# A four-layer graph network on one core: edge records in another order, half-height attribute products, ungated gathers, count rows turned by DMA

### What is the reference?

```python
# third layer (edges: row = src, col = dst)
h = x @ W + b
agg = segment_sum(h[col], row)
deg = segment_sum(ones, row)
x += agg * where(deg > 0, 1 / deg, 0)[:, None]

# fourth layer
edge_in = concatenate([h[row], h[col], edge_attr], axis=-1)
msg = relu(edge_in @ W1.T + b1) @ W2.T + b2
agg = segment_sum(msg, row)
gx, gh = agg @ W_ih.T + b_ih, h @ W_hh.T + b_hh      # then the gates of a GRU
```

### What was edited?

Records are stored so that the four records of a partition in a group lie together in HBM: the place of each record is computed anew on VectorE (five small operations), and a group is loaded with one transfer of 1280 bytes a partition in place of one of attributes and one of ends. ScalarE copies the attributes out of the loaded records. The attribute product of a pair of chunks was one matmul of 128 partitions with a matrix half of which was zero (512 columns); it becomes two of 64 partitions, 256 columns each, with results in different PSUM banks. The wait for sums inside the gathers is gone. The second one-hot is no longer compared anew on VectorE but widened from the first on ScalarE. In the convolution, the count rows come into SBUF twice, plain for the degree and turned by a transposing DMA for the product; the transposes on TensorE and their copies on VectorE are gone.

```diff
         dl_dram = dram("dl_dram", [S, P], F32)
-        rec_dram = dram("rec_dram", [SL * P + P, REC], I32)
+        rec_dram = dram("rec_dram", [(SL + U) * P, REC], I32)
...
                 @block.vector
                 def _(dve):
                     TT, TS, STT = nc.vector.tensor_tensor, nc.vector.tensor_scalar, nc.vector.scalar_tensor_tensor
+                    r = Order(dve, row_order)
+                    r.did(TS(in_chunk[:], edge_place[:], P - 1, 2, ALU.bitwise_and, ALU.logical_shift_left))
+                    r.did(TS(in_group[:], edge_place[:], 7, U - 1, ALU.logical_shift_right, ALU.bitwise_and))
+                    r.link(TS(edge_place[:], edge_place[:], 9, 9, ALU.logical_shift_right, ALU.logical_shift_left))
+                    r.link(TT(in_chunk[:], in_chunk[:], in_group[:], ALU.bitwise_or))
+                    TT(edge_place[:], edge_place[:], in_chunk[:], ALU.bitwise_or).then_inc(rows_turned, 1)
                     dve.nop().then_inc(rest_ready, 2)
 
                     dve.nop().then_inc(new_taken, 2)
...
-            rowsT = [sb(f"g_rowsT{q}", [P, NT, P], F16, ctx) for q in range(2)]
+            rowsT = [sb(f"g_rowsT{q}", [P, NT, P], F16, ctx) for q in range(4)]
...
             p_conv = [ps(f"g_p_conv{v}", [P, 2, D], F32, ctx) for v in range(2)]
             norm_scales("n3", x_sb)
             applied = sem("g_applied")
...
+            def load_rows(sp, t, q):
+                sp.dma_start(rows[q][:], by_src[bass.ds(t * P, P), :]).then_inc(rows_in[q], 16)
+
+            def load_turned(sp, t, q):
+                sp.dma_start_transpose(rowsT[q][:], by_src[bass.ds(t * P, P), :]).then_inc(rowsT_in[q], 16)
+
             with nc.Block() as block:
                 @block.sync
                 def _(sp):
                     sp.dma_start(gw[:], a["L2_W"].rearrange("(k p) d -> p k d", k=2)).then_inc(g_in, 16)
                     sp.dma_start(g_brow[:], a["L2_b"].partition_broadcast(P)).then_inc(g_in, 16)
+                    for t in range(2):
+                        load_rows(sp, t, t)
+                    for t in range(4):
+                        load_turned(sp, t, t)
 
                 @block.tensor
                 def _(pe):
...
             with nc.Block() as block:
                 def source_tiles(engine, work):
 
-                    with engine.Fori(0, NT // 2) as i:
-                        for q in range(2):
-                            work(i * 2 + q, q, i)
+                    with engine.Fori(0, NT // 4) as i:
+                        for q in range(4):
+                            work(i * 4 + q, q, i)
 
                 @block.sync
                 def _(sp):
-                    def load(t, q, i):
-
-                        sp.wait_ge(blocks, t * 5 + 5)
-                        sp.nop().then_inc(waits_passed, 1)
+                    def load_over(t, q):
                         sp.wait_ge(counted, t + 1)
                         sp.nop().then_inc(waits_passed, 1)
-                        sp.dma_start(rows[q][:], by_src[bass.ds(t * P, P), :]).then_inc(rows_in[q], 16)
-
-                    source_tiles(sp, load)
-                    load(NT - 1, 0, 0)
+                        load_rows(sp, t, q % 2)
+                        sp.wait_ge(conv_ready, t - 3)
+                        sp.nop().then_inc(waits_passed, 1)
+                        load_turned(sp, t, q)
+
+                    for t in (2, 3):
+                        sp.wait_ge(counted, t + 1)
+                        load_rows(sp, t, t % 2)
+                    with sp.Fori(1, NT // 4) as i:
+                        for q in range(4):
+                            load_over(i * 4 + q, q)
+                    load_over(NT - 1, 0)
 
                 @block.tensor
                 def _(pe):
-                    pe.nop().then_inc(blocks, 10)
-
-                    def turn(t, q, b):
-
-                        pe.wait_ge(blocks_out, t * 5 + b + 1)
-                        for k in range(5):
-                            m = nc.tensor.transpose(p_block[(b + q) % 2][:, k, :], rows[q][:, (b * 5 + k) * P:(b * 5 + k + 1) * P], ident16[:])
-                        m.then_inc(blocks, 1)
-
-                    def convolve(q, b):
-                        for k in range(b * 5, b * 5 + 5):
-                            m = nc.tensor.matmul(p_conv[q][:].rearrange("p n d -> p (n d)"), rowsT[q][:, k, :],
+                    def work(t, q, i):
+                        pe.wait_ge(rowsT_in[q], i * 16 + 16)
+                        pe.wait_ge(x_added, t + 1)
+                        for k in range(NT):
+                            m = nc.tensor.matmul(p_conv[q % 2][:].rearrange("p n d -> p (n d)"), rowsT[q][:, k, :],
                                                  hw_parts[:, k].rearrange("p n d -> p (n d)"), start=(k == 0), stop=(k == NT - 1))
-                        return m
-
-                    def work(t, q, i):
-
-                        ahead = not (isinstance(t, int) and t == NT - 1)
-                        if ahead:
-                            pe.wait_ge(rows_in[1 - q], (i + q) * 16 + 16)
-                        pe.wait_ge(blocks_out, t * 5 + 7)
-
-                        pe.wait_ge(x_added, t + 1)
-                        for b in range(5):
-                            if ahead:
-                                turn(t + 1, 1 - q, b)
-                            m = convolve(q, b)
                         m.then_inc(conv_ready, 1)
 
-                    pe.wait_ge(rows_in[0], 16)
-                    for b in range(5):
-                        turn(0, 0, b)
                     source_tiles(pe, work)
-                    work(NT - 1, 0, 0)
+                    work(NT - 1, 0, NT // 4)
 
                 @block.scalar
...
-                    dve.nop().then_inc(blocks_out, 2)
-
-                    def take(t, q):
-                        for b in range(5):
-                            dve.wait_ge(blocks, t * 5 + b + 11)
-                            nc.vector.tensor_copy(rowsT[q][:, b * 5:b * 5 + 5, :], p_block[(b + q) % 2][:]).then_inc(blocks_out, 1)
-                        take(t + 1, 1 - q)
-                        finish(t, q)
-
-                    take(0, 0)
+                        finish(t, q % 2)
+
...
-                attr_w = sb("attr_w", [P, 2, D], F32, inner)
+                attr_w = sb("attr_w", [P, D], F32, inner)
-                            sp.wait_ge(w_zero, 2)
-                            sp.dma_start(attr_w[0:ED, 0, :], a["m_W1T"][2 * D:]).then_inc(m_in, 16)
-                            sp.dma_start(attr_w[ED:, 1, :], a["m_W1T"][2 * D:]).then_inc(m_in, 16)
+                            for half in range(2):
+                                sp.dma_start(attr_w[half * ED:(half + 1) * ED, :], a["m_W1T"][2 * D:]).then_inc(m_in, 16)
+                            sp.wait_ge(w_zero, 1)
-                            nc.gpsimd.memset(attr_w[:], 0.0).then_inc(w_zero, 1)
-                attrs = [sb(f"m_attrs{q}", [P, 4, ED], F32, inner) for q in range(4)]
-                ends = [sb(f"m_ends{q}", [P, 4, ENDS], I32, inner) for q in range(4)]
+                group_rows = [sb(f"m_group_rows{q}", [P, U, REC], I32, inner) for q in range(4)]
+                attrs = [sb(f"m_attrs{q}", [P, U, ED], F32, inner) for q in range(2)]
+                ends = [rows[:, :, ED:ED + ENDS] for rows in group_rows]
...
-                p_pre = [ps(f"p_pre{q}", [P, 4, D], F32, inner) for q in range(2)]
+                p_pre = [ps(f"p_pre{q}", [P, 2, 2, D], F32, inner) for q in range(2)]
-                ends_in = [sem(f"e_ends_in{q}") for q in range(4)]
-                attrs_in = [sem(f"e_attrs_in{q}") for q in range(4)]
+                group_in = [sem(f"e_group_in{q}") for q in range(4)]
+                attrs_ready = sem("e_attrs_ready")
...
                     @block.sync
                     def _(sp):
                         def load(g, slot):
-                            rows = rec_dram[bass.ds(g * (4 * P), 4 * P), :].rearrange("(u p) c -> p u c", p=P)
-                            sp.dma_start(ends[slot][:], rows[:, :, ED:ED + ENDS]).then_inc(ends_in[slot], 16)
-                            sp.dma_start(attrs[slot][:], rows[:, :, 0:ED].bitcast(F32)).then_inc(attrs_in[slot], 16)
+                            sp.dma_start(group_rows[slot][:], rec_dram[bass.ds(g * (U * P), U * P), :].rearrange("(p u) c -> p u c", u=U)
+                                         ).then_inc(group_in[slot], 16)
 
                         def load_over(g, slot):
                             sp.wait_ge(idx_ready, g - 1)
                             sp.wait_ge(local_ready, g - 1)
-                            sp.wait_ge(attrT_ps, g - 1)
+                            sp.wait_ge(attrs_ready, g - 1)
                             sp.nop().then_inc(waits_passed, 1)
                             load(g, slot)
 
...
                             pool.wait_ge(pre_added, g + 1)
                             pool.nop().then_inc(waits_passed, 1)
```

(93 more changed lines are left out.)

### Where does the old version spend its time?

One profiled execution on the slowest core, in us unless ns is written; L12 is line 12 of the kernel. 1 busy time (PEld: TensorE's weight loads), 2 busy tenths in 40 slices (PEclk: granted clock), 3 DMA queues, 4 the chain that ended last, 5 costly groups with the idle time before them and its releaser, 6 DMA issues. The chain is left out here.

```text
span 4148.4 us, 64832 instructions
## 1 busy us (share of the span) xinstructions
PE 3369.1 (81%) x15864; PEld 2228.2 (54%) x15865; DVE 2422.1 (58%) x7649; ACT 1215.4 (29%) x2817; POOL 2118.8 (51%) x1868
## 2 busy tenths in 40 slices
PE   6377888787787888767989898998797888888878
PEld 4145565555555555554555555554455555555544
DVE  8756767777777777683131313222655666666668
ACT  0122333333333333224131313131444232222222
POOL 0356888888888887602636363620000455555510
PEclk9986767777777777787999999999899999999999
DMA  6259656555555656514535353532131433333320
GB/s 255 51 134 291 139 136 139 135 139 138 137 136 139 141 137 139 108 19 122 181 108 187 117 175 104 189 103 74 52 118 59 102 98 99 97 100 97 100 57 21
DMA packets 490926, 505.23 MB, mean 122 GB/s; under 512 B 225547, under 2 KB 396009, under 8 KB 490743
## 3 DMA queue, kind: packets, MB, share of 16 engines
q0 software_dynamic: 141664, 236.21, 23.5%
q1 hardware_dynamic: 336458, 248.05, 20.9%
q10 hardware_dynamic: 12749, 20.33, 1.4%
HBM read 433.87 MB, written 70.53 MB: 122 GB/s over the span
## 5 line engine op out<-in xcount | busy, mean ns | idle before, releaser
L1065 PE MATMUL p_out<-rows,hot 128*128 128x266 f32 x2048 | 824.6, 556 | 41.2 <-DVE rows L1184 28.3
L990 POOL DMA_INDIRECT count_dram<-number,place x384 | 649.7, 1692 | 153.1 <-issue 116.1
L1065 PEld LDWEIGHTS p_out<-rows,hot 128*128 128x128 f32 x2048 | 516.5, 271 | 241.2 <-DVE rows L1184 93.2
L1601 POOL DMA_INDIRECT rec_dram<-records,edge_place x416 | 407.2, 979 | 458.4 <-PE p_hi L1634 224.4
L982 POOL DMA_INDIRECT rows<-att_dram,idx x512 | 538.2, 1051 | 164.5 <-issue 139.7
L2125 POOL DMA_INDIRECT col_rows<-col_dram,m_idx x440 | 418.3, 951 | 377.1 <-PE p_sum L2168 206.0
L1532 PE MATMUL p_hi<-cbuf,parts 128*128 128x400 f16 x1750 | 584.4, 334 | 5.7 <-issue 5.7
L1531 PE MATMUL p_lo<-cbuf,parts 128*128 128x400 f16 x1750 | 584.4, 334 | 2.7 <-issue 2.7
L1559 DVE TENSOR_TENSOR node_sum<-p_hi,low_sb 128x400 f32<-128x400 f32 x80 | 45.9, 574 | 587.7 <-ACT low_sb L1550 541.8
L1184 DVE TENSOR_TENSOR rows<-rows 128x512 f32<-128x512 f32 x512 | 349.8, 684 | 0.2 <-ACT rows L951 0.2
L2153 PE MATMUL p_pre<-attr_w,attrT 128*128 128x512 f32 x440 | 241.8, 632 | 78.3 <-ACT m_hotT L2202 76.1
(11 more groups left out here) (392 smaller groups left out, 6181.9 us busy)
## 6 DMA issues: line engine op xcount, KB each, us to landing
cbuf<-count_dram SPq DMA_DIRECT2D x40, 2500.0 KB
dl_rep<-dl_dram SPq DMA_DIRECT2D x128, 256.0 KB
count_dram<-zeros SPq DMA_DIRECT2D x20, 1000.0 KB, 19.9
g_rows<-count_dram SPq DMA_DIRECT2D x25, 800.0 KB
rec_dram<-blank ACTq DMA_DIRECT2D x1, 17600.0 KB
records<-in_edges POOLq DMA_DIRECT2D x32, 520.0 KB
key_rep<-key_dram SPq DMA_DIRECT2D x64, 256.0 KB
m_attrs<-rec_dram SPq DMA_DIRECT2D x110, 128.0 KB
```

The costliest lines, as they stand in the source:

```text
L990: nc.gpsimd.indirect_dma_start(count_dram, bass.IndirectOffsetOnAxis(ap=place[r][:, n, c:c + 1].bitcast(U32), axis=0), number[r][:, 2 * n ...
L1065: m = nc.tensor.matmul(p_out[q][:, side, 0:HALF], hot[k][:, u, :], rows[k][:, u, side * HALF:(side + 1) * HALF], start=(u == 0), stop=(u = ...
L1601: nc.gpsimd.indirect_dma_start(rec_dram, bass.IndirectOffsetOnAxis(ap=edge_place[:, at:at + 1].bitcast(U32), axis=0), records[b % 3][:, j, ...
```

### How fast was the old version?

| what | before |
|---|---|
| median of 3 runs | 4162.56 us (4162.3 to 4169.14) |
| the profiled execution | 4150.2 us, its span 4148.4 us |
| TensorE, VectorE, ScalarE, GpSimd busy | 81%, 58%, 29%, 51% of the span |
| the same between 3500 and 3700 us | 170.38, 135.07, 58.57, 113.83 us of 200 |
| mean granted TensorE clock | 0.871 of full |

### Faster or slower?

New time over old: 1.0133, so slower.

The kernel after takes 4222.2 us in the median (4197.06 to 4260.03, 10 runs) against 4162.43 us before (4159.54 to 4173.87, 10 runs): the ratio is 1.0133, with a 95% interval of 1.0100 to 1.0166. It is slower, where clearly faster was forecast. One run of the ten after, the longest, was in a slower state of the chip and is left out of the ratio.

A forecast was written before the change was run, and what follows sets the result against it. Edge groups were taken as bound by a two-group chain of 5.4 to 5.7 us a group, or TensorE's 5.7, counted as 5.75: 4162.6 - 105 (groups) - 15 (convolution) gives 4043, shaded to 4050 us, range 3995 to 4125.

The forecast's parts named there:

- the idle time put down to the sums: Edge groups: GpSimd idle 216 us of 500, the largest part, 140 us, put down to its wait for the sums.
- a chain of 10.7 to 11.5 us for two groups: Edge groups without the wait for sums: message addition through gathers to next addition, 5.4 to 5.7 us a group.
- ScalarE has room for the second one-hots: Edge groups: VectorE loses its second one-hots and ScalarE can take them; no size of its own given.
- The 64-partition products: TensorE's attribute product, 2.2 us a group: halves may overlap; if not, its present 5.7 us a group holds the pace.
- The convolution: Dropping TensorE's turning gives back 15 to 35 us if turned loads keep up; 15 us counted.
- the 0.6 to 1.4 us a tile named: Convolution, 6.8 us a tile on TensorE: dropping the turning gives back this much a tile.
- The way to slower that was named: Convolution: a turned load takes about 12 us, 130 us more against 105 less, 4188 us; slower overall given 0.11.

### Why was the prediction wrong?

**The main cause.** Taking away GpSimd's wait for sums ahead of the third gather of a group cost about 80 to 100 us. Alone, on the kernel before, it raised the time from 4171.79 to 4254.39 us and the 110 edge groups from 731 to 834 us. Put back into the kernel after, it lowered the time from 4222.2 to 4130.79 us and the groups from 816 to 738 us. The kernel was then 1.0% under the kernel before, where it had been 1.3% over it.

**Why a wait less costs time.** While GpSimd issues indirect gathers back to back, many of TensorE's semaphore increments (its signals to the engines that wait for it) reach them late; the first after a run comes 0.99 us after the run's last gather in the median of the kernel before, 1.13 us in that of the kernel after. With the gathers replaced by plain loads from SyncE none of some 1000 increments was over 0.5 us late; with gathers, the median increment of the products was 2.27 us late in the kernel before, and that of the sums 2.4 to 2.7 us in the kernel after. The wait had put GpSimd's pause where TensorE's increments were due, and the next gather started from that increment itself: 1.92 us of pause once a group. Without the wait, the next run starts only from the index copy, which stands on ScalarE behind work that itself waits for held increments. In the kernel after, this is the widening of the second one-hot, which waits for sums too, and in the kernel before without the wait the Relu, whose messages wait for the products. This chain is read from the traces; the part of the wait is shown by the two runs above. The pause grew to 2.64 us in the median and 3.0 in the mean, where most runs are of four gathers and some of eight:

```profile
POOL col_rows L2115 <- ACT m_idx L2195: 212.8, 63, 6.3
POOL col_rows L2115 <- issue: 102.8, 273, 2.2
```

This is the list of what GpSimd waited for in the kernel after (us in total, times, longest), from 3270 to 3900 us. In the same stretch of the kernel before:

```profile
POOL col_rows L2125 <- PE p_sum L2168: 178.2, 92, 2.5
POOL col_rows L2125 <- issue: 90.0, 283, 0.5
```

Before, 92 short pauses, none over 2.5 us; after, fewer groups and pauses up to 6.3 us.

**The step that failed.** The prediction took the idle time put down to the sums (140 us of 500) for time that the removal of the wait gives back, and built a chain of 10.7 to 11.5 us for two groups (5.4 to 5.7 us each) from instruction times with short hand-overs; no term of that chain is a wait for TensorE. Two groups took 15.0 us in the kernel after. The hand-over from TensorE is not short here: it was already over 2 us late in the median of the kernel before. Its trace had shown it:

```profile
3603.73 0.95 POOL L2125 DMA_INDIRECT col_rows<-col_dram,m_idx  x1 [0.30 <-issue]
...
3604.48 0.38 PE L2142 MATMUL p_attrT<-ident,m_attrs 128*128 128x128 f32 x2
...
3605.68 0.37 ACT L2200 COPY attrT<-p_attrT 128x256 f32<-128x256 f32 x1 [3.35 <-PE p_attrT L2142]
```

The turned attributes' transposes ended at 3604.86 and ScalarE's copy of them, which waited for them last, began at 3605.68, 1.00 us after the gather that ended at 3604.68. With plain loads by SyncE, and GpSimd idle, hand-overs were prompt and the loop went at 5.1 us a group after the change and 5.5 before it; whether real gathers with prompt hand-overs would reach 5.4 to 5.7 could not be tried.

**ScalarE has room for the second one-hots.** The prediction counted on this. True as busy time (about 80 of 200 us after), wrong as order: what matters is what stands ahead of the index copy. Yet moving that copy ahead of the widening alone changed nothing (4230.02 us, groups 826 us): the gathers then ran mostly in runs of eight with pauses of 5.3 us. The pause moved; it did not go.

**The 64-partition products.** Foreseen as possibly overlapped, and they are: 1.1 us a group of TensorE in place of 2.0 with plain loads, 1.3 in place of 2.2 with gathers. The Trainium skill, "TensorE: Matmul & The Clock Gate", in the section "Why this matters for your kernels", says that products with few rows placed on distinct row groups run concurrently; by that, the trace agrees, for 64 rows: the two products of a pair start 7 ns apart. The gain is off the path: TensorE's busy time isn't what the groups wait for while gathers run. With the wait for sums in place, the rest of the edge part (one load a group, half-height products, widened one-hots) gave 738 us of groups against 731 before: no gain in these two profiles.

**The convolution.** Foreseen as 15 us, measured as 34: the part alone took the kernel from 4168.33 to 4134.02 us. A tile went from 6.73 to 5.80 us, inside the 0.6 to 1.4 us a tile named, about 22 us; the other 12 come from the start, where the first sums stand 47.1 us after the first norm row in place of 58.8, since loads are sent ahead and nothing has to be turned first; this term was left out. TensorE waited 7.0 us in all for turned loads. "Advanced Engine Details and Errata" of the Trainium skill, section "X-Bar Transpose (TRN2)", states that transposing DMAs are as fast as plain ones. Here the measurement differs: from 3000 to 3100 us the packets of the turned loads took 70.6 us of the 16 DMA engines for 13.5 MB, those of the plain loads 41.0 us for 13.1 MB, 1.7 times as long a byte (1.5 times with the convolution's part alone). The loads kept TensorE fed, but the DMA engines, busy 0.37 before, are full after (last two columns: share, over 1 where packets overlap, and GB/s; before, then after):

```profile
3000.00:3100.00 100.00, 100.00 (x738) 56.43 (x735) 54.52 (x164) 48.38 (x44) 0.00 (x0) 1.00 0.37 122
```

```profile
3000.00:3100.00 100.00, 94.14 (x428) 40.60 (x426) 23.52 (x102) 53.32 (x50) 0.00 (x0) 1.00 1.12 267
```

SyncE, too, was kept 5.0 us in the median (3.4 to 8.8) by each turned load of 800 KB and 0.3 us by a plain one, as its timeline in the convolution shows:

```profile
3009.40 0.33 SPq L1797 DMA_DIRECT2D g_rows<-count_dram  x1
3009.86 4.84 SPq L1800 DMA_TRANSPOSE g_rowsT<-count_dram  x1
3015.32 0.35 SPq L1797 DMA_DIRECT2D g_rows<-count_dram  x1
3015.86 6.16 SPq L1800 DMA_TRANSPOSE g_rowsT<-count_dram  x1
```

An engine that issues them can do little else: the 25 of them took 129 us of SyncE.

**The way to slower that was named** was a turned load of 12 us a tile. It did not happen; the one that did was not among those named.

**The clock.** TensorE's granted clock in the groups was 0.98 to 1.00 before and 0.85 to 0.91 after (means over 100 us; in the trace after it goes to and fro between 2.4 and 1.2 GHz). TensorE also stood idle longer after. With the convolution's part alone (3300 to 3900 us) and with plain loads (3300 to 3700 us), where it stood idle as little as before or less, the clock was 1.00. That the idle time lowers the clock fits this and was not tested by itself. How much of the 84 us is the clock was not separated; with the wait put back the groups took 738 us although the clock was only 0.90 to 0.95.

### What carries over to other kernels?

A wait that shows as idle time may be what keeps two engines in step: before taking it away, name what releases the next start in its absence, and follow that back to the slowest hand-over. Where GpSimd issues indirect gathers back to back beside TensorE, compare the end of TensorE's instruction with the start of the engine that waits for it; if a microsecond or more lies between, a pause in the gathers where those increments are due may cost less than letting the gathers run on. Undo each part of a bundled change alone: here one part alone was worth -34 us and another alone +83.

### What did the runs show of the hardware?

- Most of TensorE's semaphore increments that fall due in the second half of a run of four indirect gathers on GpSimd are held, and come about 1.0 us after the run's last gather, several at once (in the kernel before without the wait, increments due at 3602.10, 3602.32, 3604.97 and 3605.90 came from 3606.21 to 3606.37). TensorE's next instructions go on meanwhile. VectorE's and ScalarE's increments come within 0.01 us in the same loop wherever they are on record.
- It is not so in every stage with gathers: in the first layer, from 500 to 1400 us of the kernel before, at most 13% of TensorE's increments of a kind were over 0.5 us late, beside gathers and scatters of 1.05 and 1.69 us each; in the second layer, from 2000 to 2400 us beside the record scatters, about 30% of the sums' and 40% of the state products' were. Not every increment in a run is held either. Whether GpSimd's own writing of the transfers, its queue's traffic or something else holds them, and why here and not there, stays open.
- Pairs of 64-partition products into two PSUM banks start 7 ns apart and take little more than half of the time: four of 256 columns are busy 1.13 us a group, where two of 128 partitions and 512 columns were busy 2.05 us.
- Transposing loads of 800 KB from HBM moved in packets of 256 bytes and took 1.5 to 1.7 times the DMA engines' time a byte that plain loads took beside them, and each kept SyncE's queue about 5 us, where a plain one kept it 0.3 us.
